# Turning the weights with a transposing DMA before they are quantised

**Profile.** The page is one execution under the profiler, slowest core; times in us unless marked ns, Lnnn a source line. Parts: engine busy times, 40 slices in busy tenths (PEclk is TensorE's granted clock), DMA queues, the critical chain, the costliest instruction groups (busy, mean ns, idle before and its releaser), DMA issues.

```text
span 505.5 us, 7620 instructions
## 1 busy us (share of the span) xinstructions
PE 486.9 (96%) x2218; PEld 273.3 (54%) x2218; DVE 313.9 (62%) x521; ACT 219.9 (44%) x300; POOL 194.2 (38%) x166
## 2 busy tenths in 40 slices
PE   8999999999997888799999999999999999999997
PEld 4444445455443333488544458844446884444785
DVE  4999888898789899741577761067775104545211
ACT  3777767777865764622244440034443003333100
POOL 2222212243165666552356561045565103454300
PEclk9999999999998998999999999999999999999999
DMA  7444444432121221001000000100000000000011
GB/s 183 108 86 114 112 84 114 90 73 38 24 41 21 30 33 21 0 22 41 22 0 0 0 0 22 41 21 0 0 0 0 24 38 23 0 0 0 0 43 41
DMA packets 12432, 19.08 MB, mean 38 GB/s; under 512 B 1152, under 2 KB 5248, under 8 KB 12416
## 3 DMA queue, kind: packets, MB, share of 16 engines
q0 software_dynamic: 5504, 6.29, 8.4%
q1 hardware_dynamic: 6912, 12.59, 7.5%
HBM read 20.97 MB, written 4.19 MB: 50 GB/s over the span
## 4 chain that ended last, share of the span: by engine, by line
PE 81%; issue 7%; DVE 7%; ACT 3%; DMA 1%; POOL 1%; DVEq 0%; ACTq 0%; POOLq 0%
PE pair L782 33%; PE acc L803 23%; PE pair L702 10%; PE acc L718 10%; DVE w_q L480 3%; ACT half_b L315 1%; PE acc L693 1%; PE w_bank L710 1%; PE x_bank L728 1%; DVE w_q L485 1%; DVE h L633 1%; PE acc L745 1%; ACT silu L395 1%; DMA w_in<-w_proj 1%; PE w_bank L816 1%
## 5 line engine op out<-in xcount | busy, mean ns | idle before, releaser
L782 PE MATMUL pair<-x2T,WT 128*128 128x512 f16 (+1 forms) x1024 | 226.9, 382 | 0.0
L782 PEld LDWEIGHTS pair<-x2T,WT 128*128 x1024 | 100.2, 99 | 119.5 <-issue 4.7
L273 POOL TENSOR_TENSOR sq_acc<-sq_acc,silu 128x512 f32<-128x512 f32 x64 | 99.2, 1549 | 127.9 <-ACT silu L395 127.9
L803 PE MATMUL acc<-WpT,h_hi 128*128 128x512 f32 x256 | 101.1, 395 | 0.0
L803 PE MATMUL acc<-WpT,h_lo 128*128 128x512 f32 x256 | 99.8, 390 | 0.0
L633 DVE TENSOR_TENSOR h<-silu,pair 128x512 f32<-128x512 f32 x64 | 43.9, 686 | 52.5 <-PE pair L782 46.8
L395 ACT ACTIVATE silu<-h 128x512 f32<-128x512 f32 x64 | 40.3, 629 | 82.9 <-DVE h L633 82.9
L380 ACT ACTIVATE silu<-pair 128x512 f32<-128x512 f32 x64 | 37.9, 591 | 77.0 <-PE pair L782 77.0
L718 PE MATMUL acc<-scores,VT 128*128 128x512 f32 x128 | 58.4, 599 | 0.4 <-DVE X L454 0.4
L702 PE MATMUL pair<-C,normed 128*128 128x512 f32 x128 | 57.7, 593 | 0.0
L676 DVE SCALAR_TENSOR_TENSOR X<-acc,inv_rms,X 128x512 f32<-128x512 f32 (+1 forms) x16 | 12.0, 751 | 71.7 <-PE acc L803 66.7
(11 more groups left out here) (60 smaller groups left out, 419.5 us busy)
## 6 DMA issues: line engine op xcount, KB each, us to landing
X<-x SPq DMA_DIRECT2D x16, 256.0 KB, 2.9
C<-ctx SPq DMA_DIRECT2D x16, 256.0 KB, 2.7
w_in<-w_gate_up POOLq DMA_DIRECT2D x16, 256.0 KB, 3.9
out<-X SPq DMA_DIRECT2D x16, 256.0 KB, 2.0
w_in<-w_proj POOLq DMA_DIRECT2D x8, 256.0 KB, 4.0
```

Source lines behind the costliest of these rows:

```text
L273: nc.gpsimd.tensor_tensor(sq_acc[:, :], sq_acc[:, :], silu[cc % 2][:, :], ALU.add).then_inc(acc_ready, 1)
L782: last = nc.tensor.matmul(pair[p][:, side, :], w[:, k * P:(k + 1) * P], rows, start=(k == 0 and part == 0), stop=(k == KD - 1 and part == 1))
L803: last = nc.tensor.matmul(acc[u % 2][:, :], rows[:, c, u * P:(u + 1) * P], WpT[:, c, :], start=(c == 0 and part == 0), stop=(c == HC - 1 a ...
```

**Starting point.**

| | us |
|---|---|
| median of three runs | 507.44 |
| lowest and highest | 507.21, 508.93 |
| the profiled execution's own time | 507.25 |
| its span | 505.5 |
| TensorE matmul busy | 486.9 |
| VectorE busy | 313.9 |
| ScalarE busy | 219.9 |
| GpSimd busy | 194.2 |
| attention part, to the first FFN matmul | 0 to 132.8 |
| one attention slot, 75.82 to 83.63 | 7.81 |
| block 0: chunks, to the first projection matmul | 132.8 to 212.1 |
| block 0: projection | 212.1 to 242.6 |
| blocks 1 to 3 | 242.6 to 505.5 |

**Reference program.**

```python
def ternary_quant(w, g=64):                   # along the columns of w
    w = w.astype(bfloat16)
    w_g = w.reshape(-1, g)
    scale = clip(mean(abs(w_g), axis=-1, keepdims=True), 1e-08, None)
    q = clip(round(w_g / scale), -1, 1)
    return (q * scale).reshape(w.shape)
# x, ctx (16, 128, 512) f32; w_gate_up (4096, 512); w_proj (512, 2048)
Q = layernorm(x)
x = x + einsum('bvn,bnm->bvm', ctx, sigmoid(einsum('bdn,bdm->bnm', Q, ctx) / sqrt(128)))
gate, up = split(layernorm(x) @ ternary_quant(w_gate_up).T, 2)
h = silu(gate) * up
x = x + rms_norm(h) @ ternary_quant(w_proj).T
```

**Patch.** The raw bf16 piece is transposed by a DMA from SBUF to SBUF, issued on SyncE, straight into its final place (w_gate_up) or into an unused part of x2T (w_proj). Then a group of 64 lies along the partitions. The magnitudes are multiplied on TensorE by a block-diagonal matrix of 1/64, which gives each element its group's mean, in two matmuls of 512 columns. ScalarE copies the means to bf16. VectorE compares |w| > s - |w| and computes (s - |w|) + |w|, multiplies the two, and sets the sign in place. The weight transposes on TensorE and their evictions go; pieces of w_proj are still copied to WpT by ScalarE. Magnitudes are made two pieces ahead. The loops of block 0 are unrolled.

```diff
-        w_abs = sb("w_abs", [P, W_COLS], BF16)
-        w_q = [sb(f"w_q{i}", [P, W_COLS], BF16) for i in range(2)]
-        scale_b = sb("scale_b", [P, W_COLS], BF16)
-        half_b = sb("half_b", [P, W_COLS], BF16)
-        w_sum = sb("w_sum", [P, GPS], F32)
-        w_scale = sb("w_scale", [P, GPS], BF16)
+        w_abs = [sb(f"w_abs{i}", [P, W_COLS], BF16) for i in range(2)]
+        w_scale = [sb(f"w_scale{i}", [P, W_COLS], BF16) for i in range(2)]
+        w_diff = sb("w_diff", [P, W_COLS], BF16)
...
-        wg_rows = w_gate_up.rearrange("(n t p) d -> n p t d", t=2, p=P)
+        wg_rows = w_gate_up.rearrange("(t n p) d -> n p t d", t=2, p=P)
...
+        def turned(n):
+
+            if not isinstance(n, int):
+                return WT[:, bass.ds(n * 2, 2), :].rearrange("p a n -> p (a n)")
+            if n < GU_STEPS:
+                return WT[:, 2 * n:2 * n + 2, :].rearrange("p a n -> p (a n)")
+            return wp_turned[(n - GU_STEPS) % 4]
...
+            def turn(n):
+                sp.wait_ge(w_in_landed[n % 2], 16 * (n // 2 + 1))
+                if n >= GU_STEPS:
+                    wait(sp, wp_ready, n - GU_STEPS - 3)
+                sp.dma_start_transpose(turned(n).rearrange("p (a r) -> p a r", r=P),
+                                       w_in[n % 2][:, :]).then_inc(w_turned[n % 2], 16)
+
+            load_x(0, 0)
+            load_ctx(0, 0)
+            load_x(1, 1)
+            load_ctx(1, 1)
+            turn(0)
+            for b in range(2, B):
+                load_x(b, b % 2)
+                turn(b - 1)
+                load_ctx(b, b % 2)
+            for n in range(LAST, STEPS):
+                turn(n)
...
+            def load_w(n, p, turns):
+
+                wait(pool, w_turned[p], turns)
                 src = wg_rows[n] if isinstance(n, int) else wg_rows[bass.ds(n, 1)].rearrange("a p t d -> (a p) t d")
-                pool.dma_start(w_in[p][:, :].rearrange("p (t d) -> p t d", t=2), src).then_inc(wt_in[p], 16)
-
-            def load_wp(j, f):
-
-                wait(pool, w_quant, j * 2 + (GU_STEPS + f - 1))
-                src = wp_rows[f, j] if isinstance(j, int) else wp_rows[f, bass.ds(j, 1)].rearrange("a p c -> (a p) c")
-                pool.dma_start(w_in[f][:, :], src).then_inc(wt_in[f], 16)
+                pool.dma_start(w_in[p][:, :].rearrange("p (t d) -> p t d", t=2), src).then_inc(w_in_landed[p], 16)
+
+            def load_wp(n):
+
+                pool.wait_ge(w_turned[n % 2], 16 * (n // 2))
+                pool.dma_start(w_in[n % 2][:, :], wp_rows[n % 2, (n - GU_STEPS) // 2]).then_inc(w_in_landed[n % 2], 16)
...
-            def spread_scales(n):
-
-                act.wait_ge(wscale_ready, n + 1)
-                wait(act, w_step, n * 4 - 2)
-                s = w_scale[:, :].unsqueeze(2).broadcast_to([P, GPS, GROUP])
-                nc.scalar.activation(half_b[:, :].rearrange("p (g e) -> p g e", e=GROUP), s, ACT.Copy,
-                                     scale=0.5).then_inc(wb_ready, 1)
-                nc.scalar.activation(scale_b[:, :].rearrange("p (g e) -> p g e", e=GROUP), s,
-                                     ACT.Copy).then_inc(wb_ready, 1)
-
-            def wt_out(n):
-
-                act.wait_ge(wt_done, n + 1)
-                dst = WT[:, bass.ds(n * 2, 2), :] if not isinstance(n, int) else WT[:, 2 * n:2 * n + 2, :]
-                nc.scalar.activation(dst.rearrange("p a n -> p (a n)"), w_bank[:, :], ACT.Copy).then_inc(wt_ready, 1)
+            def scale_out(n, p, part):
+
+                act.wait_ge(wsum_done, n * 2 + (part + 1))
+                if not isinstance(n, int) or n >= 2:
+                    act.wait_ge(w_step, (n - 1) * Q_OPS)
+                nc.scalar.activation(w_scale[p][:, part * D:part * D + D], w_bank[:, :], ACT.Copy).then_inc(wscale_ready, 1)
...
+            def wp_out(i):
+
+                act.wait_ge(w_quant, GU_STEPS + i + 1)
+                j, f = i // 2, i % 2
+                dst = WpT[:, CPS * f:CPS * (f + 1), j * P:(j + 1) * P]
+                nc.scalar.activation(dst, turned(GU_STEPS + i).rearrange("p (c d) -> p c d", d=P),
+                                     ACT.Copy).then_inc(wp_ready, 1)
...
-            def group_scales(n, p, landed):
-
-                dve.wait_ge(wt_in[p], landed)
-                nc.vector.tensor_reduce(w_sum[:, :], w_in[p][:, :].rearrange("p (g e) -> p g e", e=GROUP), AX.X, ALU.add,
-                                        apply_absolute_value=True).then_inc(wsum_ready, 1)
-
-            def round_scales(n):
-                dve.wait_ge(wsum_ready, n + 1)
-                wait(dve, wb_ready, n * 2)
-                nc.vector.tensor_scalar(w_scale[:, :], w_sum[:, :], 1.0 / GROUP, BF16_1E8, ALU.mult,
-                                        ALU.max).then_inc(wscale_ready, 1)
-
-            def magnitudes(n, p):
+            def magnitudes(n, p, landed):
+                dve.wait_ge(w_turned[p], landed)
+                if not isinstance(n, int) or n >= 2:
+                    dve.wait_ge(wsum_done, n * 2 - 2)
+                    dve.wait_ge(w_step, n * Q_OPS - (Q_OPS + 1))
+                nc.vector.tensor_scalar(w_abs[p][:, :].bitcast(U32), turned(n).bitcast(U32), 0x7FFF7FFF, None,
+                                        ALU.bitwise_and).then_inc(wabs_ready, 1)
+
+            def q_floor(n, p):
+                dve.wait_ge(wscale_ready, n * 2 + 2)
+                nc.vector.tensor_scalar(w_scale[p][:, :], w_scale[p][:, :], BF16_1E8, None, ALU.max).then_inc(w_step, 1)
+
+            def q_minus(n, p):
                 wait(dve, w_quant, n)
-                nc.vector.tensor_scalar(w_abs[:, :].bitcast(U32), w_in[p][:, :].bitcast(U32), 0x7FFF7FFF, None,
-                                        ALU.bitwise_and).then_inc(wabs_ready, 1)
-
-
+                dve.wait_ge(w_step, n * Q_OPS + 1)
+                nc.vector.tensor_tensor(w_diff[:, :], w_scale[p][:, :], w_abs[p][:, :], ALU.subtract).then_inc(w_step, 1)
 
             def q_mask(n, p):
-                wait(dve, wt_done, n - 1)
-                dve.wait_ge(wb_ready, n * 2 + 1)
-                dve.wait_ge(wabs_ready, n + 1)
-                nc.vector.tensor_tensor(w_q[p][:, :], w_abs[:, :], half_b[:, :], ALU.is_gt).then_inc(w_step, 1)
-
-            def q_hat(n, p):
-                dve.wait_ge(wb_ready, n * 2 + 2)
-                dve.wait_ge(w_step, n * 4 + 1)
-                nc.vector.tensor_tensor(w_q[p][:, :], w_q[p][:, :], scale_b[:, :], ALU.mult).then_inc(w_step, 1)
-
-            def q_minus(n, p):
-                dve.wait_ge(w_step, n * 4 + 2)
-                nc.vector.tensor_tensor(w_q[p][:, :], w_q[p][:, :], w_abs[:, :], ALU.subtract).then_inc(w_step, 1)
+                dve.wait_ge(w_step, n * Q_OPS + 2)
+                nc.vector.tensor_tensor(w_scale[p][:, :], w_abs[p][:, :], w_diff[:, :], ALU.is_gt).then_inc(w_step, 1)
 
             def q_plus(n, p):
-                dve.wait_ge(w_step, n * 4 + 3)
-                nc.vector.tensor_tensor(w_q[p][:, :], w_q[p][:, :], w_abs[:, :], ALU.add).then_inc(w_step, 1)
+                dve.wait_ge(w_step, n * Q_OPS + 3)
+                nc.vector.tensor_tensor(w_diff[:, :], w_diff[:, :], w_abs[p][:, :], ALU.add).then_inc(w_step, 1)
+
+            def q_keep(n, p):
+                dve.wait_ge(w_step, n * Q_OPS + 4)
+                nc.vector.tensor_tensor(w_diff[:, :], w_diff[:, :], w_scale[p][:, :], ALU.mult).then_inc(w_step, 1)
 
             def q_sign(n, p):
-                dve.wait_ge(w_step, n * 4 + 4)
-                nc.vector.scalar_tensor_tensor(w_q[p][:, :].bitcast(U32), w_in[p][:, :].bitcast(U32), 0x80008000,
-                                               w_q[p][:, :].bitcast(U32), ALU.bitwise_and,
+                dve.wait_ge(w_step, n * Q_OPS + 5)
+                nc.vector.scalar_tensor_tensor(turned(n).bitcast(U32), turned(n).bitcast(U32), 0x80008000,
+                                               w_diff[:, :].bitcast(U32), ALU.bitwise_and,
                                                ALU.bitwise_or).then_inc(w_quant, 1)
...
                         if first and p == 0:
+                            q_floor(n, f)
+                            q_minus(n, f)
                             q_mask(n, f)
-                            q_hat(n, f)
-                            q_minus(n, f)
-                            if more:
-                                group_scales(n + 1, 1 - f, j * 16 + 16 * ((GU_STEPS + 1 + cc // 2) // 2 + 1))
                             q_plus(n, f)
-                            if more:
-                                round_scales(n + 1)
-                            else:
-                                q_sign(n, f)
-                        if first and p == 1 and more:
+                        if first and p == 1:
+                            q_keep(n, f)
                             q_sign(n, f)
-                            magnitudes(n + 1, 1 - f)
+                            if n + 2 < STEPS:
```

(170 more changed lines are left out.)

89 lines of the change are left out of this document (42 added, 47 removed).

**Predicted.** TensorE was taken to bound the attention part, unchanged, and DVE and GpSimd in turn block 0: eight steps taking 70 to 74 us instead of 79, with the tail about 8 us less, giving 499 us, range 485 to 540.

**Outcome.** Change in run time: +0.7%.

| | before | changed |
|---|---|---|
| median of eight runs, us | 507.26 | 510.65 |
| lowest and highest | 506.71, 508.93 | 509.78, 512.55 |
| the profiled execution's own time | 507.25 | 511.86 |
| its span | 505.5 | 509.8 |

The ratio of changed to before is 1.007, with a 95% interval of 1.0052 to 1.0088: slower by 0.7%, about 3.4 us. The forecast was 499 us, faster by 8 us.

The account below looks back on a forecast made before the run.

Parts of the forecast that it names:

- The attention part was to stay as it is: Attention part: TensorE sets the pace with slots of 7.81 us, unchanged if the turned weights come in time.
- The swap of eight transposes for two matmuls of 512 columns: Attention slot on TensorE: 0.45 us of weight transposes become two bf16 matmuls, 0.43 us.
- A transposing DMA of up to about 7 us: Attention part: 256 KB on one queue, 24 times, hides in a slot of 7.8 us if up to about 7 us each.
- The named way to the slow side: Transposing DMA of 10 us: sixteen slots stretch 2.2 us each, with eight later ones about 545 us; slower overall given 0.30.
- The sixteen chunks of block 0: First FFN block: chunks from 132.8 to 212.1 us, 79 us, where undisturbed ones would take 55 us.
- the forecast of 70 to 74: First FFN block: eight steps at 8.7 to 9.2 us take 70 to 74 us instead of 79.
- Block 0's step: First FFN block: a quantisation step of two chunks, 9.7 to 9.9 us before, falls to 8.7 to 9.2 us.
- the round trip from VectorE through ScalarE's spreads: First FFN block: the chain DVE to ScalarE to DVE, with two ScalarE spreads per step, goes as scales are decoupled.
- 5.1 us of GpSimd's additions and 3.6 us of VectorE's packed operations: First FFN block, per step: four GpSimd additions and six DVE operations run one after the other, 8.7 us.
- the 6 us tail of the last piece: End of the first FFN block: most of the 6 us tail that quantises the last piece goes.

**Why the prediction was wrong.**

The forecast was 499 us, 8 us faster; the measured time was 510.65 us against 507.26 (ratio 1.007, interval 1.0052 to 1.0088), inside the range of 485 to 540 but on its slow side. The main cause of the slowdown is the program order into which the change put its new waits in the attention part. The first FFN matmul came 6.4 us later (139.17 instead of 132.78 us), and 4.1 of these go with the order alone: when only that was mended (the third x load ahead of the first transposing DMA, the first residual ahead of a wait for a transposed piece, and in the last four slots the weight load ahead of the second layernorm's rstd) it came at 135.07, and the kernel took 506.50 us, with the kernel before at 508.29 beside it (ratio 0.9958, interval 0.9939 to 0.9978). The second cause is that block 0, where the whole gain was to come from, gave 2.1 us instead of 8: 3.4 in its chunks, of which its projection took 1.3 back.

Point by point:

- The attention part was to stay as it is if the transposed weights came in time. This step failed. The swap of eight transposes for two matmuls of 512 columns was priced well: a middle slot went from 7.81 to 7.74 us. What was not looked at were the first slots and the last four. At the start the third x load stood behind the transposing DMA on SyncE, which was issued only at 10.03 us, when its weights were there; TensorE waited 1.71 us for the first magnitudes and 1.94 us for a residual that stood behind later magnitudes. Slot 3 began 5.4 us late. With the start alone reordered slot 3 began at 26.58 instead of 30.38 us, and the kernel took 507.85 us, ratio 0.9993 (0.9970 to 1.0016). Not all of the rest is a loss: magnitudes are made two pieces ahead, so 17 pieces are summed before the first FFN matmul where 15 were transposed, 0.9 us of work that block 0 no longer has.
- A transposing DMA of up to about 7 us was to hide in a slot of 7.8 us. The DMA took 3.1 us, well below that, and the whole stretch still did not hide. The bound treated the DMA as alone in its slot. It stood in a loop with the load (4.0 us), magnitudes, one quantisation pass, the variance and rstd, one turn of which took 9.1 to 9.3 us against slots of 8.24. With the load moved ahead of rstd, and nothing else, the first FFN matmul came at 137.32 instead of 139.17 us and the ratio to before was 1.0021 (0.9994 to 1.0049).
- The Trainium skill, in "Advanced Engine Details and Errata", X-Bar Transpose (TRN2), says that transposing DMAs on this chip are as fast as regular ones. The trace agrees: 3.1 us to landing for 256 KB in bf16, and 3.1 us for the plain 256 KB load of ctx. The named way to the slow side, a DMA of 10 us, was not what happened.
- The sixteen chunks of block 0 were read as 79 us, up to 212.1 us. That is the end of the wait for the last piece, inside the projection; the chunks ended at 207.12 us and took 74.3. The changed kernel's took 70.9, inside the forecast of 70 to 74 by luck, since it was set against a base that was 5 us too high: 3.4 us were gained and not 5 to 9.
- Block 0's step was to fall from 9.7 to between 8.7 and 9.2 us, because the reduction and the round trip from VectorE through ScalarE's spreads go. This was wrong in what set it. The kernel before was already held by VectorE and GpSimd excluding one another: with GpSimd's sum of squares cut to one column, and ScalarE's spreads untouched, its step fell from 9.71 to 7.80 us and its time from 508.29 to 494.51 us. So removing the spreads could bring little.
- The step after the change was mis-sized: 5.1 us of GpSimd's additions and 3.6 us of VectorE's packed operations made 8.7 us, and 9.52 was measured. The sum left out the sign pass of 0.69 us, whose two inputs also lie in SBUF and which waited for an addition in the kernel before; with it the estimate is 9.4. By the same estimate the kernel before has 8.9 (5.0 of additions, 0.43 of magnitudes and five passes of 0.69), against 9.71 measured. So the change put the floor (the pass that keeps the scale at 1e-8 or more, 0.43 us, and 0.90 beside an addition) into what the two engines do in turns, and what it took away, the reduction, was not part of it. No run tests these two sums by themselves.
- VectorE's operations, each at its time alone, add up to 5.7 us a step after the change and 6.6 before, so the change did take 0.9 us away. But in one step's rows they took 9.6 us, 3.9 of them waiting, against 9.0 and 2.4 us before. The subtraction took 3.21 us instead of 0.69, the magnitudes 1.35 instead of 0.43, the floor 0.90 instead of 0.43. The work that was saved came back as waiting. VectorE read as busy for 60.23 of 62 us, and two fifths of that is blocked time.
- With the same cut of GpSimd's sum of squares the changed kernel's step fell from 9.52 to 7.86 us and its time to 498.96 us, with not one VectorE operation less. With the weight loads of block 0 left out instead, the step fell only to 8.89 us.
- The Trainium skill, in "SBUF — State Buffer", Who interferes with whom, says that VectorE and GpSimd share a pair of SBUF ports under an exclusive lock, that the later one is blocked for a whole instruction, and that a VectorE instruction with two SBUF inputs contends with a GpSimd instruction that reads SBUF. The traces agree on the exclusion: the subtraction ended 0.56 us after the second addition had, and the reduction, with one SBUF input, took 1.20 us on average, and 1.21 beside an addition. They do not bear out that the later one is blocked: the subtraction's record begins 0.15 us before that of the first addition, and it waited for both. By the rule on two inputs the sign pass belongs to the excluded ones too; in the kernel before, beside an addition, it took 1.63 instead of 0.68 us.
- Most of the 6 us tail of the last piece was to go. It did not: the projection waited 2.27 us for the last piece, where before it had waited 2.28, since the last step's three passes of VectorE took 1.58, 1.66 and 1.67 us beside GpSimd's additions.
- Block 0 also lost some 1.6 us in the profiled execution that the forecast had no term for. After the wait for the last piece TensorE's granted clock (the share of full speed that it was given) was 0.72 over 6 us, while the matmuls of the projection ran one after another, and nothing hid it.

What stays open: why the executions with the start reordered spread over 5.3 us (504.88 to 510.23) where those of the kernel before spread over 2.7. The profiled one was the slowest of them, at a granted clock of 1.00, and no quicker one was profiled. Open too is why the clock fell behind the wait in some executions and not in others.

**What to carry to other kernels.**

When a change replaces one engine's work by a DMA, look for its place in every in-order queue that it enters, above all in the first and last rounds of a pipeline: a DMA of 3.1 us cost 3.8 us at the start through what stood behind it, and one load behind one small operation closed a loop of 9.2 us. Add up such a loop (load, transposing DMA, the operations between, the issue of the next load) and hold it against the round, not the DMA alone. And where VectorE and GpSimd work side by side on SBUF, count both in one sum before crediting a saved VectorE operation: here two fifths of VectorE's "busy" time was waiting, and cutting one GpSimd addition to a column was worth 12 to 14 us, where 0.9 us less work a step on VectorE and 35 us less on ScalarE over the kernel were worth 2 in block 0.

**What the runs showed of the hardware that was not expected.**

- A VectorE operation can lose to two GpSimd additions in a row, although its record begins before the first of them: 162.80 us for the subtraction, 162.95 and 164.19 for the additions, and it ended at 166.01. GpSimd had issued a weight load just before; with these loads left out the same operation waited for one addition only (1.65 us), and so it did in the changed kernel's own first step without a load (200.86, 1.65 us).
- Transposing DMAs come in many small packets: the queue's packets rose from 6,912 to 32,256, 26,496 of all packets below 512 bytes instead of 1,152, and yet a 256 KB transpose landed in 3.1 us.
- The granted clock can fall behind a short wait of TensorE, but need not. After the wait of 2.3 us in the projection it was 0.72 over 6 us in the profiled executions of the changed kernel, of the one without the loads and of the one with both reorderings (matmuls every 0.43 us instead of 0.23 for part of it), and stayed at 1.00 in those with one reordering each, where block 0 took 106.1 and 105.7 us instead of 107.7.
